# Linear attention rebuilt in two stages, and slot and shared experts rearranged, in a four-layer tower kernel

### What is the reference?

```python
# attention of layer 2, x = layernorm(h)
y = xp[:, 0:T] * w_dw[:, 0] + xp[:, 1:T+1] * w_dw[:, 1] + xp[:, 2:T+2] * w_dw[:, 2]
x = x + einsum('btd,ed->bte', y, w_pw)
q, k, v = split(einsum('btd,ed->bte', x, w_qkv))
attn = num / (denom + 1e-06)          # linear attention over phi(q), phi(k), v
attn = einsum('btd,ed->bte', attn, w_o)
delta = x - shift_by_one_token(x)
gate = sigmoid(einsum('btd,ed->bte', delta, w_gate) + b_gate)
x = x + gate * attn
h = layernorm(x) * ln_g + ln_b
gw = softmax(einsum('btd,ed->bte', h, w_moe_gate))       # 4 experts
hid = silu(einsum('btd,efd->btef', h, w1) + b1)
out = x + einsum('bte,bted->btd', gw, einsum('btef,edf->bted', hid, w2) + b2)

# feed-forward of layer 2: top 2 of 8 experts with 640 slots each, and a shared expert
expert_in = einsum('nec,nh->ech', dispatch, x)
hmid = silu(einsum('ech,ehf->ecf', expert_in, w1) + b1)
y = einsum('nec,ech->nh', combine, einsum('ecf,efh->ech', hmid, w2) + b2)
out = y + 0.1 * (silu(x @ sw1 + sb1) @ sw2 + sb2)
```

### What was edited?

linear_mix_inputs now works on pairs of tiles in one instruction where it had one per tile, with the convolution two pairs ahead, ScalarE normalising (scale and bias in one activation) and taking x1 and v; x1 is turned back from x1T instead of being a second product. linear_mix_out is a new single stage for the sigmoid, output product, norm, logits, softmax and biases, in groups of four tiles. In slot_experts the halves of the second weights have two buffers, the activation output has six instead of four, and the first weights' buffers are shared with the shared expert, whose second slice is loaded and split at the end of slot_experts. The shared expert runs four units in f2a and four in f2c. Loops of linear_mix_inputs and of the output, norm and bias stages are unrolled.

```diff
-def weighted_bias(nc, K, S, cw, b2_dram, acc, experts):
...
+    RING = 3
     with Stage(nc, "a2p") as S:
         wpw, wg, wv = (S.sb(n, [P, KC, DIM]) for n in ("wpw", "wg", "wv"))
...
+        wdw, bg, off = S.sb("wdw", [P, KC, CONV]), S.sb("bg", [P, DIM]), S.sb("off", [P, TILES])
+        xs = S.sb("xs", [P, 2, 2, DIM])
+        xp = S.sb("xp", [P, RING, KC, 4, SEQ + 2])
+        yT = S.sb("yT", [P, 2, KC, 4, SEQ])
+        dT = S.sb("dT", [P, 2, KC, 4, SEQ])
+        pT = S.ps("pT", [P, KC, 2, P])
+        pXT = [S.ps(f"pXT{s}", [P, KC, 2 * P]) for s in TWO]
+        pX = [S.ps(f"pX{s}", [P, 2, DIM]) for s in TWO]
+        pV, pG = S.ps("pV", [P, 2, DIM]), S.ps("pG", [P, 2, DIM])
         norm = Norm(S, K, h, ready=True)
...
                 norm.on_gpsimd(pool)
+                pool.memset(xp[:, :, :, :, 0:2], 0.0).then_inc(zeroed, 1)
+                pool.memset(dT[:, :, :, :, 0:1], 0.0).then_inc(zeroed, 1)
+                pool.memset(v[:, :, :, HD:], 1.0).then_inc(zeroed, 1)
+            @block.scalar
+            def _(act):
...
+                act.wait_ge(off_ready, 1)
+                normalise(0)
+                normalise(1)
+                pad(0)
+                normalise(2)
+                pad(1)
+                for i in range(PAIRS):
+                    if i + 3 < PAIRS:
+                        normalise(i + 3)
+                    if i + 2 < PAIRS:
+                        pad(i + 2)
+                    keep(i)
+            @block.tensor
+            def _(pe):
+                def turn(i):
+                    pe.wait_ge(normed, 2 * i + 2)
+                    if i:
+                        pe.wait_ge(xp_ready, i)
+                    for s in TWO:
+                        for c in range(KC):
+                            mm = pe.transpose(pT[:, c, s], xs[:, i % 2, s, c * P:(c + 1) * P], K["ident"][:])
+                    mm.then_inc(turned, 1)
+                def mix(i):
+                    pe.wait_ge(convolved, i + 1)
+                    if i >= 2:
+                        pe.wait_ge(z_ready, i - 1)
+                    for m in range(KC):
+                        for c in range(KC):
+                            mm = pe.matmul(pXT[i % 2][:, m], wpw[:, c, m * P:(m + 1) * P], yT[:, i % 2, c].rearrange("p b t -> p (b t)"),
+                                           start=m == 0 and c == 0, stop=c == KC - 1, skip_group_check=True)
+                    mm.then_inc(mixed, 1)
+                def back(i):
+                    pe.wait_ge(z_ready, i + 1)
+                    if i >= 2:
+                        pe.wait_ge(x1_taken, i - 1)
+                    for s in TWO:
+                        for c in range(KC):
+                            mm = pe.transpose(pX[i % 2][:, s, c * P:(c + 1) * P], x1T[:, c, (2 * i + s) * P:(2 * i + s + 1) * P], K["ident"][:])
+                    mm.then_inc(backed, 1)
+                def value(i):
+                    if i:
+                        pe.wait_ge(v_taken, i)
+                    for s in TWO:
+                        for c in range(KC):
+                            mm = pe.matmul(pV[:, s], x1T[:, c, (2 * i + s) * P:(2 * i + s + 1) * P], wv[:, c],
+                                           start=s == 0 and c == 0, stop=c == KC - 1, skip_group_check=True)
+                    mm.then_inc(v_made, 1)
+                def gates(i):
+                    pe.wait_ge(d_ready, i + 1)
+                    if i:
+                        pe.wait_ge(g_taken, i)
+                    for s in TWO:
+                        for c in range(KC):
+                            mm = pe.matmul(pG[:, s], dT[:, i % 2, c, 2 * s:2 * s + 2].rearrange("p b t -> p (b t)"), wg[:, c],
+                                           start=s == 0 and c == 0, stop=c == KC - 1, skip_group_check=True)
+                    mm.then_inc(g_made, 1)
+                turn(0)
+                turn(1)
+                pe.wait_ge(conv_weights_in, 32)
+                mix(0)
+                pe.wait_ge(weights_in, 48)
+                for i in range(PAIRS):
+                    if i + 2 < PAIRS:
+                        turn(i + 2)
+                    if i + 1 < PAIRS:
+                        mix(i + 1)
+                    back(i)
+                    value(i)
+                    gates(i)
...
+                def convolve(i):
+                    dve.wait_ge(xp_ready, i + 1)
+                    if i >= 2:
+                        dve.wait_ge(mixed, i - 1)
+                    for j in range(CONV):
+                        for c in range(KC):
+                            n = (i * CONV + j) * KC + c
+                            taps, y = xp[:, i % RING, c, :, j:j + SEQ], yT[:, i % 2, c]
+                            if j == 0:
+                                dve.tensor_scalar(y, taps, wdw[:, c, 0:1], None, ALU.mult).then_inc(tap, 1)
+                            else:
+                                dve.wait_ge(tap, n - KC + 1)
+                                mm = dve.scalar_tensor_tensor(y, taps, wdw[:, c, j:j + 1], y, ALU.mult, ALU.add)
+                                mm.then_inc(tap, 1)
+                    dve.wait_ge(tap, (i + 1) * CONV * KC)
+                    dve.sem_inc(convolved, 1)
+                def add_input(i):
+                    dve.wait_ge(mixed, i + 1)
+                    dve.tensor_tensor(images(x1T[:, :, tokens(i)]), images(pXT[i % 2][:]), xp[:, i % RING, :, :, 2:], ALU.add).then_inc(z_ready, 1)
+                    dve.wait_ge(z_ready, i + 1)
+                    if i >= 2:
+                        dve.wait_ge(g_made, i - 1)
+                    z = images(x1T[:, :, tokens(i)])
+                    dve.tensor_tensor(dT[:, i % 2, :, :, 1:], z[:, :, :, 1:], z[:, :, :, 0:SEQ - 1], ALU.subtract).then_inc(d_ready, 1)
+                def take_gate(i):
+                    dve.wait_ge(g_made, i + 1)
+                    dve.tensor_tensor(gate[:, 2 * i:2 * i + 2], pG[:], bc(bg[:].unsqueeze(1), [P, 2, DIM]), ALU.add).then_inc(g_taken, 1)
                 norm.on_vector(dve)
                 dve.wait_ge(norm.rstd_ready, 1)
...
+                dve.scalar_tensor_tensor(off[:], norm.mean[:], -1.0, norm.rstd[:], ALU.mult, ALU.mult).then_inc(off_ready, 1)
                 convolve(0)
-                with dve.Fori(0, PAIRS - 1) as i:
+                dve.wait_ge(weights_in, 48)
+                for i in range(PAIRS):
                     add_input(i)
+                    if i + 2 < PAIRS:
+                        convolve(i + 2)
+                    take_gate(i)
...
+def linear_mix_out(nc, D, K, h, x1, gate, ctx, xT, cw):
...
+    groups = TILES // 4
+    with Stage(nc, "b2o") as S:
+        wo, affine, wgate = S.sb("wo", [P, KC, DIM]), S.sb("affine", [P, 2, KC]), S.sb("wgate", [P, KC, E2])
+        b2, cwT = S.sb("b2", [E2, DIM]), S.sb("cwT", [E2, TOKENS])
+        xt, prod, xs = S.sb("xt", [P, 2, KC, P]), S.sb("prod", [P, 2, 2, DIM]), S.sb("xs", [P, 2, DIM])
+        mean, var, diff, rstd, off = (S.sb(n, [P, TILES]) for n in ("mean", "var", "diff", "rstd", "off"))
+        logits, mx, sm = S.sb("logits", [P, TILES, E2]), S.sb("mx", [P, TILES]), S.sb("sm", [P, TILES])
+        pT = [S.ps(f"pT{s}", [P, BANK]) for s in TWO]
+        pO = [S.ps(f"pO{s}", [P, 2, DIM]) for s in TWO]
+        pN = [S.ps(f"pN{s}", [P, KC, P]) for s in TWO]
+        pL = S.ps("pL", [P, TILES, E2])
...
+                def open_gate(g):
+                    act.activation(gate[:, rows(g)], gate[:, rows(g)], ACT.Sigmoid).then_inc(opened, 1)
+                def copy_turned(g):
+                    for t in range(4 * g, 4 * g + 4):
+                        act.wait_ge(turned, t + 1)
+                        act.activation(xt[:, t % 2], halves(t % 2), ACT.Copy).then_inc(xt_ready, 1)
...
+                open_gate(0)
+                copy_turned(0)
+                open_gate(1)
+                copy_turned(1)
+                open_gate(2)
+                copy_turned(2)
+                open_gate(3)
+                act.wait_ge(weights_in, 48)
+                norm_group(0)
+                copy_turned(3)
+                norm_group(1)
+                norm_group(2)
+                norm_group(3)
+                act.wait_ge(centred, 1)
+                act.activation(logits[:], logits[:], ACT.Exp).then_inc(exped, 1)
+                for n in range(groups):
+                    act.wait_ge(cw_turned, n + 1)
+                    act.activation(cwT[:, n * BANK:(n + 1) * BANK], pT[n % 2][0:E2], ACT.Copy).then_inc(cwT_ready, 1)
+            @block.tensor
+            def _(pe):
+                def turn(t):
+                    if t >= 2:
+                        pe.wait_ge(xt_ready, t - 1)
+                    for c in range(KC):
+                        mm = pe.transpose(halves(t % 2)[:, c], ctx[:, t, c * P:(c + 1) * P], K["ident"][:])
+                    mm.then_inc(turned, 1)
+                def outward(g):
+                    turn(4 * g)
+                    for t in range(4 * g, 4 * g + 4):
```

(203 more changed lines are left out.)

298 lines of the change are left out of this document (126 added, 172 removed).

### What does the profiler show before the change?

The page is one execution under the profiler, slowest core; times in us unless marked ns, Lnnn a source line. Parts: engine busy times, 40 slices in busy tenths (PEclk is TensorE's granted clock), DMA queues, the critical chain, the costliest instruction groups (busy, mean ns, idle before and its releaser), DMA issues. The chain is left out here.

```text
span 2454.1 us, 40589 instructions
## 1 busy us (share of the span) xinstructions
PE 2006.5 (82%) x15106; PEld 1611.6 (66%) x15136; DVE 1314.0 (54%) x2566; ACT 811.2 (33%) x1627; POOL 671.6 (27%) x540
## 2 busy tenths in 40 slices
PE   7868989985988767678667999998999996835776
PEld 6437878874446544545547899897799995413565
DVE  2237644544778786556543433446356655465647
ACT  0323355542015521123143544544244443012222
POOL 0003343014027601006202212101633435037621
PEclk9989899997999965989758999997999998877989
DMA  4288452223001100000001100004323323000000
GB/s 132 78 235 239 142 215 63 67 69 97 0 12 36 29 0 16 0 11 2 6 0 70 35 17 17 0 0 161 116 90 108 112 67 90 33 3 0 0 14 34
DMA packets 81503, 148.41 MB, mean 60 GB/s; under 512 B 15175, under 2 KB 57550, under 8 KB 77134
## 3 DMA queue, kind: packets, MB, share of 16 engines
q1 hardware_dynamic: 75214, 129.64, 16.8%
q0 software_dynamic: 6144, 16.79, 2.1%
HBM read 93.95 MB, written 47.97 MB: 58 GB/s over the span
## 5 line engine op out<-in xcount | busy, mean ns | idle before, releaser
L698 DVE TENSOR_TENSOR a2m_hid_lo<-a2m_act_out,a2m_hid_hi 128x512 fp32r<-128x512 f32 x128 | 88.3, 750 | 172.3 <-ACT a2m_hid_hi L686 172.3
L681 ACT ACTIVATE a2m_act_out<-a2m_pH,a2m_b_now 128x512 f32<-128x512 f32 x128 | 86.9, 689 | 199.7 <-PE a2m_pH L577 194.9
L575 PE MATMUL a2m_pY<-a2m_w_hi,a2m_hid_hi 128*128 128x256 f32 x512 | 145.2, 284 | 0.6
L576 PE MATMUL a2m_pY<-a2m_w_lo,a2m_hid_hi 128*128 128x256 f32 x512 | 144.9, 283 | 0.0
L577 PE MATMUL a2m_pY<-a2m_w_hi,a2m_hid_lo 128*128 128x256 f32 x512 | 144.9, 283 | 0.0
L3252 DVE TENSOR_TENSOR se_hid_lo<-se_act_out,se_hid_hi 128x320 fp32r<-128x320 f32 x128 | 100.2, 802 | 45.2 <-ACT se_hid_hi L3218 45.2
L575 PE MATMUL a2m_pH<-a2m_x_hi,a2m_w_hi 128*128 128x512 f32 x256 | 100.7, 393 | 16.0 <-POOL a2m_w_lo L634 16.0
L3229 ACT ACTIVATE se_act_out<-se_pH,se_b 128x320 f32<-128x320 f32 x128 | 69.2, 541 | 127.0 <-PE se_pH L577 100.1
L632 POOL TENSOR_TENSOR a2m_w_hi<-a2m_w,all_one 128x2048 fp32r<-128x2048 f32 x8 | 28.8, 3600 | 291.1 <-PE a2m_pY L577 222.9
L575 PEld LDWEIGHTS a2m_pY<-a2m_w_hi,a2m_hid_hi 128*128 128x128 f32 x512 | 98.2, 192 | 3.7 <-issue 3.0
L576 PE MATMUL a2m_pH<-a2m_x_lo,a2m_w_hi 128*128 128x512 f32 x256 | 100.4, 392 | 0.0
(11 more groups left out here) (677 smaller groups left out, 5634.1 us busy)
## 6 DMA issues: line engine op xcount, KB each, us to landing
a_rel_dram<-a0p_rel SPq DMA_DIRECT2D x128, 128.0 KB, 2.4
f_w<-in_f_w SPq DMA_DIRECT2D x16, 1024.0 KB, 5.2
a0m_base<-a_rel_dram SPq DMA_DIRECT2D x64, 128.0 KB, 3.4
a0m_rel<-a_rel_dram SPq DMA_DIRECT2D x16, 512.0 KB, 4.8
f0w_w<-in_f_w SPq DMA_DIRECT2D x2, 4096.0 KB, 18.5
a2m_w<-in_a_w SPq DMA_DIRECT2D x8, 1024.0 KB, 4.8
tok_xt<-in_tok_x SPq DMA_DIRECT2D x16, 384.0 KB, 3.0
f_x_slots<-f2a_zero SPq DMA_DIRECT2D x8, 640.0 KB, 7.3
```

The source lines that it names most:

```text
L575: pe.matmul(out, a[0], b[0], start=n == 0, stop=False)
L576: pe.matmul(out, a[0], b[1], start=False, stop=False)
L681: act.activation(act_out[:, n], pH[n][:], func, bias=b1_now[:, s, n:n + 1]).then_inc(pre_taken[n], 1)
L698: dve.tensor_tensor(hid_lo[:, g % 2, n], act_out[:, n], hid_hi[:, g % 2, n].bitcast(F32), ALU.subtract).then_inc(low_made[n], 1)
```

### What were the times without the change?

| | us |
|---|---|
| median of 3 runs (2460.24 to 2470.68) | 2460.69 |
| the profiled execution, its own time | 2455.96 |
| its span in the trace | 2454.1 |
| busy: TensorE 82%, weight load 66%, VectorE 54%, ScalarE 33%, GpSimd 27% of the span | |
| a2p, from its first weight load (966.2) to that of a2q | 115.4 |
| output product, norm, softmax and biases, from the first weight load of b2o (1190.2) to that of a2m (1287.8); the sigmoid stands ahead of it | 97.6 |
| f2a, from its first load (1667.7) to that of se | 99.6 |
| the last indirect scatter of f2a leaves GpSimd at | 1753.6 |
| se, 1767.3 to 2028.3 | 261.0 |
| f2c, 2028.3 to 2084.6 | 56.3 |

### Faster or slower?

The edit saved 4.6% of the run time.

The changed kernel takes 2352.0 us (median of 3 runs, 2347.79 to 2385.24) against 2460.69 before, 108.7 us less by the medians. The ratio is 0.9537, interval 0.948 to 0.9595, which is a gain of about 114 us (4.6%).

What follows compares the result with a forecast made beforehand. It took TensorE's 32-bit products and hand-overs between engines to bound the linear-attention parts, and TensorE at full clock the expert stages. Terms -43 -20 -11 +3 -12 summed to -83 us, giving 2378 us, range 2350 to 2405.

Steps and rivals of the forecast that it cites:

- -43 us for the inputs: Inputs of linear attention, 115.4 us: with pairs two ahead TensorE is the longest engine; eight pairs end after about 72 us.
- -20 us for the output stage: Output to biases, about 103 us in four stages: only borders, staging copies and hand-overs go; -20 us taken, not -35.
- The 392 ns: Inputs stage: price of a 256-column product, half of that per transpose, giving about 6.3 to 6.8 us a pair.
- The clock part: Output to biases: the bias products stay at clock 0.50, so -20 us instead of the -35 that full clock would give.
- Routing, -11: Routing: a shared unit of about 11.5 us leaves it, and the scatter, issuing until 1753.6 us, then ends it too.
- Combine, +3 foretold: Combine: it gains the shared unit but loses a load and two splits before its first product, +3 us.
- Slot experts, -12: Slot experts, 31.5 us each: doubled second halves move GpSimd's weight splits out of the first products, -1.5 us each.
- the 750 ns of 512 columns elsewhere: Slot experts: VectorE's 320-column low halves take 802 ns, longer than this, so GpSimd's weight splits seem to slow them.
- The case for a slower kernel: Both rebuilt stages at clock 0.5, scatter holding routing's end, combine paying its unit in full: about 2475 us; slower 0.02.

### Why was the prediction wrong: right stages, two gains sized too small?

The forecast was 2378 us with a range of 2350 to 2405, a gain of 83 us. By the ratio the gain is about 114 us (0.9537, which is 2347 us), and the stages' traces show 107.7. The main cause of the outcome is the linear attention's inputs stage, which went from 115.4 to 63.3 us since TensorE now runs through in it, and next to it the output stage, from 103.3 to 72.4 us with its inner borders gone. The four stages that were forecast to gain did; the step that failed is the size of two terms, -43 us for the inputs (measured -52.1) and -20 us for the output stage (measured -30.9). They make 20 of the 24.7 us by which the sum was short.

**Inputs, -43 foretold, -52.1 measured.** That TensorE would set the pace was right: with the value product computed twice, 14.2 us of added products lengthened the stage by 14.2 us (77.5 for 63.3), and with the lookahead cut to one pair it took 96.1 us, TensorE idle 2.9 us a pair for the convolution. What TensorE waited for in this stage in the kernel before:

```profile
PE a2p_pT L2410 <- DVE a2p_xs L214: 21.5, 8, 11.9
PE a2p_pXT L2419 <- DVE a2p_yT L2343: 17.4, 8, 2.4
```

The forecast named the second, the convolution; the normalised rows cost 21.5 us as well, 11.9 of them ahead of the first pair, where 9.3 us stay in the changed kernel. What failed is the sizing of the new stage at about 72 us: 6.3 to 6.8 us a pair, which leaves 17.6 to 21.6 us for the norm and the first convolution ahead. The pair was priced at 392 ns for a product of 256 columns and half of that for a transpose. The timeline of the changed kernel, TensorE over one pair, has it otherwise (columns: start, us, engine, line, operation, count):

```profile
992.90 0.60 PE L2322 MATMUL a2p_pT<-all_ident,a2p_xs 128*128 128x128 f32 x4
...
993.33 1.89 PE L2331 MATMUL a2p_pXT<-a2p_yT,a2p_wpw 128*128 128x256 f32 x8
...
995.06 0.60 PE L2342 MATMUL a2p_pX<-all_ident,b2b_x1T 128*128 128x128 f32 x4
995.50 1.89 PE L2350 MATMUL a2p_pV<-a2p_wv,b2b_x1T 128*128 128x256 f32 x8
...
997.23 1.89 PE L2360 MATMUL a2p_pG<-a2p_wg,a2p_dT 128*128 128x256 f32 x8
...
998.96 0.60 PE L2322 MATMUL a2p_pT<-all_ident,a2p_xs 128*128 128x128 f32 x4
```

Four transposes occupy 0.43 us (992.90 to 993.33), 107 ns each; four products of 256 columns 1.73 us, 432 ns each, and they are eight instructions: a float32 product is issued as two, a transpose as one. So a transpose costs a quarter of a product of twice its width, not half. A pair is 12 x 0.432 + 8 x 0.107 = 6.04 us; the distance from 992.90 to 998.96 is 6.06. The forecast's own prices give 6.27: they were too low for the product and too high for the transpose, and that the two errors nearly cancel is luck. The 8.7 us between 72 and 63.3 lie in both parts: 1.9 to 5.9 us for pairs taken at 6.3 to 6.8 us instead of 6.06, and 2.8 to 6.8 us for what lies outside the eight pairs, which is 14.8 us (63.3 less 8 x 6.06). The 392 ns came from a row of before that counts x64 for 32 products: it is the mean duration of one of two overlapping instructions, not the distance from one product to the next.

**Output to biases, -20 foretold, -30.9 measured.** The forecast named borders, copies and hand-overs and guarded the sum against a low clock. The clock part was right: the bias products again ran at 0.50, 22.1 us with the softmax's end. What failed is the size, -20 us, for which no waits were added up. The waits of the kernel before, TensorE in this stretch:

```profile
PE b2n_pT L2258 <- DVE b2n_xs L214: 12.3, 1, 12.3
PE a2b_pW L765 <- DMA a2b_b<-in_a_b: 9.8, 1, 9.8
PE b2o_tp_pT L1457 <- DMA b2o_wo<-in_a_wo: 9.5, 1, 9.5
PE a2b_pB L769 <- DVE a2b_cwT L778: 3.4, 8, 0.4
```

Three idle times at borders are 31.6 us: the sigmoid and the first weights, the head of the norm, the softmax and the load of the biases. In the changed kernel they are 3.9, 0.4 and 1.9 us:

```profile
PE b2o_pT L2712 <- DMA b2o_wo<-in_a_wo: 3.9, 1, 3.9
...
PE b2o_pT L2773 <- DVE b2o_logits L2829: 1.9, 1, 1.9
...
PE b2o_pN L2734 <- ACT b2o_xs L2671: 0.4, 1, 0.4
```

That is 25.4 us of the 30.9, more than the whole term. Over the stretch TensorE's idle time fell from 39.4 to 11.5 us and its busy time from 63.95 to 60.86. With product and norm put in series inside the one stage, only 5.0 us came back, the 5.9 us wait for the norm of the first group.

**Routing, -11 and -11.0: right.** With one shared unit less, TensorE is busy in 40.86 of the last 41.6 us, up to 1 us from the end at 1709.6, and the last scatter leaves GpSimd at 1704.8.

**Combine, +3 foretold, -0.4 measured.** The head came out as foretold: the first product comes 2.7 us after the stage's start instead of 10.7. The rest takes 53.2 us for four units where it took 45.6 for three, so the fourth unit cost 7.6 and not the 11.5 us that the forecast put on it. TensorE's busy time grew by 10.85 us (37.16 to 48.01), and 3 us of idling behind the first product went; no run shows why.

**Slot experts, -12 and -13.3: right, and for the reason given, though the mean hid its shape.** The low halves are what VectorE subtracts for the second products of an expert, 16 times in each. Their mean of 802 ns was not a general slowdown, and to set it against the 750 ns of 512 columns elsewhere pointed the right way by luck: one of the 16 took 4.9 us, another 1.4, and the rest 0.49. The durations of before in one expert (min/median/max ns, the first four low halves), and GpSimd beside them:

```profile
L3252 DVE TENSOR_TENSOR se_hid_lo<-se_act_out,se_hid_hi x4: 478/926/4901, 1809.2 to 1815.7; 128x320 fp32r<-128x320 f32 x4
```

```profile
1806.60 3.60 POOL L3162 TENSOR_TENSOR se_w_hi<-f_w,all_one 128x2048 fp32r<-128x2048 f32 x1 [7.81 <-PE se_pY L577]
1810.28 4.75 POOL L3164 TENSOR_TENSOR se_w_lo<-f_w,se_w_hi 128x2048 fp32r<-128x2048 f32 x1
```

The long one starts at 1810.5 and lasts until 1815.4, GpSimd's subtraction from 1810.28 to 1815.03. ScalarE then waited 3.7 us for a free output and TensorE 1.7 us for ScalarE, 11.7 us over the experts of the 13.3 gained. With one buffer and six outputs the stage took 249.7 us, with two buffers and four outputs 247.6, against 247.7 with both changes and 261.0 before. With one and four, as before, it took 264.1; two of its experts ran at a granted clock of 0.95, 1.8 us longer each. The Trainium skill, "SBUF — State Buffer", section "SBUF: two separate sides", calls the port pair that VectorE and GpSimd share an exclusive lock, taken for a whole instruction by whichever starts first, and says that a VectorE operation with two SBUF inputs is caught by it only against a GpSimd operation that reads SBUF. By that rule the trace agrees: VectorE's subtraction of two SBUF tiles took 4.9 us beside GpSimd's, and in the changed kernel its subtraction from PSUM, beside the same kind of GpSimd instruction, did not wait (0.42 us, below).

**The case for a slower kernel.** The forecast put it at about 2475 us without adding it up: both rebuilt stages at half clock (122 and 105 us), routing without a gain and a full unit of 11.5 us in the combine give about 2480 us, or 2469 with the gain of the slot experts. It did not come: the rebuilt stages had mean clocks of 0.88 and 0.67, and routing gained its 11 us.

### What carries over to other kernels?

Before pricing a stage that TensorE will bound, count instructions and start-to-start distances in a timeline, products and transposes apart; a mean duration in a group row is neither, and half the width is not half the price. Price the time ahead of the first pair as a term of its own. When stages are merged, add up the waits of the bounding engine at the borders first (here 31.6 us, of which 25.4 went), and only then think of overlap (here about 5 us). A wait can cost more than itself: with 2.9 us of idling ahead of each mix, TensorE's own work in the inputs stage took 10.3 us longer at a lower granted clock. Where a mean duration looks odd for its size, look at its minimum and maximum: one instruction held for 4.9 us needs only to be moved or buffered once, and either of two cures was enough.

### What did the runs show of the hardware?

- VectorE's subtraction of two SBUF tiles was held until a GpSimd subtraction had ended (4.9 us for 0.49). With one input in PSUM it was not: in the changed kernel, beside a GpSimd subtraction from 1766.29 to 1770.91, it took 0.42 us, and all 40 of its kind took 0.42 to 0.43:

```profile
1767.05 0.42 DVE L3373 TENSOR_TENSOR se_x_lo<-se_pT,se_x_hi 128x256 fp32r<-128x256 f32 x1
```

```profile
1766.29 4.62 POOL L3289 TENSOR_TENSOR f_w_lo<-f_w,f_w_hi 128x2048 fp32r<-128x2048 f32 x1 [16.68 <-ACT f_w_hi L3343]
```

- The attend stage of layer 2, which no kernel here changed, is at one of two speeds: 49.7 us at a granted clock of 0.91 (the row below, from the kernel with one pair ahead in the inputs stage), or 85.4 us at 0.50 in the profiled execution of the changed kernel, with the same 1280 instructions, products on 64 by 64 tiles, and TensorE busy in 82.26 of the 85.4 us. The kernel with one buffer and four outputs in slot_experts had the slow form too (85.5 us at 0.50). What decides between the two was not found out.

```profile
1114.40:1164.10 49.70, 46.53 (x1280) 42.69 (x1280) 33.24 (x64) 0.00 (x0) 30.20 (x16) 0.91 0.02 4
```

- The bias products, with four rows of weights, ran at clock 0.50 before and after, with TensorE busy 20.77 of 27.8 us before and 18.29 of 22.1 us after.
- With the convolution one pair ahead, TensorE stood idle 2.95 us ahead of each mix. Four of the seven mixes from 985 us on then took 3.2 to 3.8 us, at a granted clock of 0.60 over the one from 1021.4 to 1024.5, and three took 1.99 us.
